# A language-model tower on eight cores: fifty TensorE products of zeros left out

**Trace summary.** The page is one execution under the profiler, slowest core; times in us unless marked ns, Lnnn a source line. Parts: engine busy times, 40 slices in busy tenths (PEclk is TensorE's granted clock), DMA queues, the critical chain, the costliest instruction groups (busy, mean ns, idle before and its releaser), DMA issues.

```text
span 292.7 us, 6065 instructions; the slowest of 8 cores (281.8 to 292.7 us)
## 1 busy us (share of the span) xinstructions
PE 266.8 (91%) x2068; PEld 175.3 (60%) x2068; DVE 218.3 (75%) x546; ACT 167.3 (57%) x262; POOL 169.2 (58%) x211
## 2 busy tenths in 40 slices
PE   8888749999999999999999999999999998978992
PEld 3466527875645445555766767576447665447892
DVE  6033238599988989688989885998995896676955
ACT  1136041251478837377667967726897867753870
POOL 4347403686456856535776655777783766746521
PEclk9999575999999996899999999999999999999999
DMA  5999961412401634411421252174133112000004
GB/s 129 124 94 179 105 82 43 140 38 91 143 6 52 203 68 114 155 28 48 142 82 22 67 177 56 46 174 132 31 122 118 42 51 74 3 1 2 0 2 143
DMA packets 19668, 24.35 MB, mean 83 GB/s; under 512 B 6853, under 2 KB 11030, under 8 KB 19638
## 3 DMA queue, kind: packets, MB, share of 16 engines
q1 hardware_dynamic: 17910, 19.64, 23.8%
q0 software_dynamic: 768, 2.75, 9.1%
q10 hardware_dynamic: 960, 1.57, 1.6%
HBM read 7.17 MB, written 2.20 MB: 32 GB/s over the span
## 4 chain that ended last, share of the span: by engine, by line
PE 50%; DVE 16%; DMA 13%; POOL 7%; issue 6%; ACT 3%; SPq 2%; ACTq 0%; DVEq 0%; POOLq 0%
DMA emb<-in_table,row_id 8%; PE ps_pv L465 8%; PE ps_L L575 3%; PE ps_L L520 3%; DVE ps_C L859 3%; PE ps_A L498 3%; PE ps_C L498 3%; DVE ps_B L859 3%; DMA inv_dram<-inv_sums 2%; PE ps_L L533 2%; PE ps_B L451 2%; PE ps_C L434 2%; ACT probs L653 2%; DVE ps_A L859 2%; PE ps_A L451 2%
## 5 line engine op out<-in xcount | busy, mean ns | idle before, releaser
L1010 POOL TENSOR_SCALAR_AFFINE_SELECT probs<-probs 128x512 f32<-128x512 f32 x64 | 41.4, 656 | 43.4 <-ACT probs L653 36.8
L465 PE MATMUL ps_pv<-probs,vx 128*17 128x128 f32 (+3 forms) x512 | 44.7, 449 | 0.7 <-POOL probs L1010 0.5
L859 DVE CUSTOM_DVE_ANT_0 ps_C<-ps_C,cst 128x512 f32<-128x512 f32 (+1 forms) x52 | 31.5, 646 | 4.2 <-PE ps_C L434 4.0
L653 ACT ACTIVATE probs<-ps_A 128x1024 f32<-128x1024 f32 (+2 forms) x34 | 30.1, 884 | 7.8 <-PE ps_A L451 7.6
L653 ACT ACTIVATE probs<-ps_B 128x1024 f32<-128x1024 f32 (+2 forms) x33 | 29.3, 887 | 7.2 <-PE ps_B L451 6.4
L653 ACT ACTIVATE probs<-ps_C 128x1024 f32<-128x1024 f32 (+2 forms) x29 | 25.3, 871 | 10.9 <-PE ps_C L451 7.6
L859 DVE CUSTOM_DVE_ANT_0 ps_B<-ps_B,cst 128x512 f32<-128x512 f32 (+1 forms) x44 | 27.5, 664 | 4.2 <-PE ps_B L434 4.2
L1018 POOL DMA_INDIRECT emb<-in_table,row_id x16 | 16.3, 1019 | 14.6 <-PE ps_B L486 7.6
L465 PEld LDWEIGHTS ps_pv<-probs,vx 128*17 128x17 f32 x512 | 10.2, 97 | 18.6 <-issue 8.6
L859 DVE CUSTOM_DVE_ANT_0 ps_A<-ps_A,cst 128x384 f32<-128x384 f32 (+1 forms) x32 | 18.9, 632 | 2.5 <-PE ps_A L434 2.3
L1048 POOL TENSOR_TENSOR hb<-h,bias_p 128x512 f32<-128x512 f32 x8 | 10.3, 1294 | 17.3 <-DVE bias_p L905 12.0
(11 more groups left out here) (356 smaller groups left out, 717.2 us busy)
## 6 DMA issues: line engine op xcount, KB each, us to landing
qs<-qk_hi SPq DMA_DIRECT2D x28, 128.0 KB, 2.6
ks<-qk_hi SPq DMA_DIRECT2D x28, 128.0 KB, 2.6
ks<-qk_lo SPq DMA_DIRECT2D x14, 128.0 KB, 2.6
qs<-qk_lo SPq DMA_DIRECT2D x14, 128.0 KB, 2.8
y<-y_raw SPq DMA_DIRECT2D x48, 32.0 KB
inv_rows<-inv_dram SPq DMA_DIRECT2D x12, 128.0 KB
out_h<-gate SPq DMA_DIRECT2D x6, 256.0 KB, 2.2
probs<-in_w_qkv SPq DMA_DIRECT2D x1, 768.0 KB, 6.0
```

The lines of the kernel that those rows point to most:

```text
L465: mm = pe.matmul(ps_pv[32 * hd:32 * hd + D + 1, P * sbk:T], vx[par][:, sbk, HG * g + hd, :], probs[sbk][:, hd % 2, hd // 2, :], start=(sbk ...
L653: act.activation(to, src, ACT.Exp, scale=SCALE).then_inc(emptied[SLOT[item, key]], 1)
L859: dve.tensor_tensor_reduce(out=src, in0=src, in1=mask[:, T - width:T], scale=1.0, scalar=LOWEST, op0=ALU.add, op1=ALU.max, accum_out=rowma ...
L1010: pool.affine_select(out=diag, in_=diag, compare_op=ALU.is_ge, fill=0.0, base=0, pattern=[[0, HG], [1, P]], channel_multiplier=-1).then_in ...
```

**Old kernel.**

| | before |
|---|---|
| time, median of three runs | 294.48 us (289.66, 294.48, 294.52) |
| the profiled execution: its own time, span of its slowest core | 294.4 us, 292.7 us (core 6) |
| spans of the eight cores | 281.8 to 292.7 us |
| TensorE products, busy | 266.8 us (91%), 2068 instructions |
| VectorE, ScalarE, GpSimd busy | 218.3 (75%), 167.3 (57%), 169.2 us (58%) |
| chain that ended last | TensorE 50%, VectorE 16%, DMA 13%, GpSimd 7%, issue 6% |

**Reference program.**

```python
h = tok_ref(x, t0, t1, t2, w0, w1, w2)        # x: 32 x 512 ids; rows of three tables, times their weights, to 256
h = h + attn_ref(layernorm(h), wq, bq, wk, bk, wv, bv, wp, bp)
h = h + ffn_ref(layernorm(h), W_r, W_k, W_v, mu_r, mu_k)

# attn_ref: 16 heads of 16, rotary q and k, causal
att = softmax(where(causal, einsum('bhtd,bhsd->bhts', q, k) / 4, -inf))
y = einsum('bhts,bhsd->bhtd', att, v).reshape(B, T, C) @ wp.T + bp

# ffn_ref
xr, xk = (mu * x + (1 - mu) * x_prev for mu in (mu_r, mu_k))
out = sigmoid(xr @ W_r.T) * (square(relu(xk @ W_k.T)) @ W_v.T)
```

**Patch.** All `fill` units are taken out of TensorE's list. They were 33 products in the head (before `R0.0`), 4 between `M4.0` and `M0.1`, 1 before `U3.3`, 4 around `U1.11`, and 8 in the tail. `warm.0` stays, and the other units of TensorE and the lists of the other engines are as they were.

```diff
     "pe": (
-        "warm.0 fill23.0@1 fill4.0@2 fill8.0@3 fill17.0@1 E0.0@B fill5.0@1 fill10.0@2 fill13.0@3 fill18.0@1 fill6.0@3 "
-        "E1.0@C h0.0@A E2.0@B E3.0@A fill11.0@3 fill7.0@3 h1.0@A fill3.0@1 E0.1@B fill9.0@2 fill12.0@2 x0.0@A fill19.0@3 "
-        "E1.1@L fill1.0@2 v0.0@C E2.1@B x1.0@A E3.1@L R0.0@C I0.0@L E0.2@B bias.0@A h0.1@C h1.1@A E1.2@C R1.0@B v1.0@A "
-        "I1.0@L E3.2@B h0.2@C x0.1@A x1.1@L E2.2@B M0.0@C M1.0@B M2.0@A h1.2@L M3.0@C M4.0@A fill25.0@1 M5.0@C "
-        "fill21.0@3 M0.1@B T.0@C R0.1@A M1.1@C I0.1@L U0.0@A M2.1@B M3.1@C U1.0@A v0.1@B M4.1@A v1.1@L M5.1@B U2.0@C "
...
-        "I0.2@L U0.3@C M3.4@B U1.3@A M4.4@C U2.3@B fill1.3@1 U3.3@A U4.3@B U5.3@C M5.4@A M0.5@C E0.3@L T.4@B M1.5@A V0.3 "
...
-        "M3.12@A U0.11@C M4.12@B V1.10 V2.10 V3.10 M5.12@A M0.13@C fill0.11@1 U1.11@B T.12@A z0.1@L U2.11@C U3.11@B "
-        "fill1.11@3 U4.11@C U5.11@A M1.13@B V0.11 M2.13@C z1.1@L M3.13@A U0.12@B V1.11 V2.11 V3.11 M4.13@A U1.12@B "
...
-        "U4.15@B U5.15@C V0.15 Y.14@A z0.2@L V1.15 V2.15 V3.15 Y.15@B z1.2@C fill5.16@1 Z1.3@A fill4.16@1 fill2.16@2 "
-        "p0.3@B fill0.16@1 p1.3@L r0.2@B r1.2@L z0.3@A z1.3@C fill1.16@3 k0.2@B r0.3@A k1.2@B r1.3@C k0.3@L o0.2@A "
...
+        "warm.0 E0.0@B E1.0@C h0.0@A E2.0@B E3.0@A h1.0@A E0.1@B x0.0@A E1.1@L v0.0@C E2.1@B x1.0@A E3.1@L R0.0@C I0.0@L "
+        "E0.2@B bias.0@A h0.1@C h1.1@A E1.2@C R1.0@B v1.0@A I1.0@L E3.2@B h0.2@C x0.1@A x1.1@L E2.2@B M0.0@C M1.0@B "
+        "M2.0@A h1.2@L M3.0@C M4.0@A M5.0@C M0.1@B T.0@C R0.1@A M1.1@C I0.1@L U0.0@A M2.1@B M3.1@C U1.0@A v0.1@B M4.1@A "
...
```

**Estimate beforehand.** The bound was taken to differ by stage: embedding gathers in the head, the chain for three middle products, a GpSimd wait in the tail. 294.5 - 1 + 1 + 1 gave about 295.5 us, range 290.5 to 301.

**Outcome.** Slower: a run takes 0.82% more time than it did.

The changed kernel took 294.77 us (median of 20 runs, 292.55 to 297.45 us), the kernel before 293.95 us (20 runs, 289.66 to 296.9 us). The ratio is 1.0082, 95% interval 1.0051 to 1.0113: slower by about 2.4 us. I give the medians of all runs beside the ratios.

What follows compares the result with a forecast made beforehand.

Steps and rivals of the forecast that it cites:

- the middle gains 1 us: Between head and tail: taking out the three products at 68.91 us, 0.75 us on the chain, counted as 1 us gained.
- the clock falls sooner in the head: Head: without the products the clock falls at about 12 us on every core, costing 1 us at most.
- the slowest core had paid for the later fall in the head already: Head: core 6 (292.7 us) already ran at 1.2 GHz after its idle stretch, even with the products in.
- the gather wait of 3.14 us: Head: TensorE idle 3.14 us until a gather landed, so ending earlier work sooner buys nothing; core 6's clock was low afterwards.
- About 1 us lost in the tail: Tail: a fall between 268.9 and 272.64 us would run part of the next 12.6 us of products at half speed.
- The strongest way to slower, 302 us: Clock stays down in the tail, 4.3 us lost, and the early fall delays the head by 4 us more.
- -1, +1 and +1 us: Forecast terms: 1 us gained in the middle, 1 us lost in the head, 1 us lost in the tail.

**Why the prediction was right in the total, and which step of it was wrong.**

The forecast was 295.5 us, hardly any change, and 294.77 us was measured against 293.95 us before; the ratio of the two is 1.0082 (interval 1.0051 to 1.0113). The main cause of that loss is that TensorE fell from 2.4 to 1.2 GHz more often in the middle and in the tail: with all fifty products out every core had a low stretch (one at 1.2 GHz) between 63 and 73 us where no core had one before, three had one at 209 to 216 us where none had, and seven of eight had one in the tail. On the mean core, the mean of the eight cores of the profiled execution, that cost 1.6 us from the first score products to the last transpose of attention output, and 1.4 us from there to the end. Of the 1.6 us about 1.2 us is the stretch at 63 to 73 us: the five cores whose only low stretch in the middle it was took 195.6 us there, and the seven cores without any before took 194.4 us. It is the activity that counts and not the place in the list: with all fifty products left in place and cut from 512 to 32 columns, the same low stretch came back on all eight cores.

- **That the middle gains 1 us was the step that failed.** The prediction priced the products of the middle at what they took on the chain of waits (0.75 us for three of them) and reckoned with no fall of the clock there. Neither half held. From the score products ahead of these three to the transposes of the row maxima behind them it took 1.62 us with them and 1.62 us without (core 3), since TensorE waited there for VectorE's row maxima anyway. And the clock, 1.00 on every core in that stretch before, was 0.86 on every core after. The middle lost 1.6 us instead. With only the four products at the end of the first group's score products put back, no core fell between 62 and 74 us. The clock row of the kernel before shows the clock with the products in it; that a stage stands at 2.4 GHz there doesn't say that it will without them.
- **That the clock falls sooner in the head, at about 12 us on every core, and that this costs at most 1 us, held in the profiled executions.** Eight cores fell between 10.8 and 13.7 us, four did before. The first score products started at 57.9 us on the mean core against 57.4 us. In four further kernels without the head's 33 products, other products put back, they started at 57.6 to 59.5 us; the two latest were measured on another chip, where the kernel before was not traced. The DMA engines were 97% busy from 8 to 30 us on the slowest core of either kernel, and TensorE then waited 4.32 us for a gather (3.14 us before): half-speed products filled time that was waited for anyway. With the head's 33 products put back alone the mean core still took 290.0 us over its runs, against 286.1 us with all fifty on the same chip and 289.7 us with all fifty out. With these 33 left out and the other 17 kept, the kernel took 293.33 us on that other chip, where the kernel before took 296.29 us (ratio 0.984, interval 0.977 to 0.991).
- **That the slowest core had paid for the later fall in the head already held.** The slowest core before reached its first score products at 61.8 us, the slowest after at 60.6 us. Before, the two slowest cores were low until 50 and 51 us; after, no core was low between 42 and 63 us. The late low stretch at 41 to 51 us of before's slowest core came not behind the gather wait of 3.14 us that the prediction named, but in a second wait, of 3.38 us, that ended at 41.5 us: in between, from 37 to 41 us, the clock was back at 2.4 GHz. The difference of the two slowest cores, 1.2 us, is -1.2 in the head, -0.2 in the middle and +2.6 us in the tail.
- **About 1 us lost in the tail, the chance of a fall counted in, was near the right size on the mean core.** It lost 1.4 us, 0.3 ahead of the first `k` product (the feed-forward product that waits for GpSimd) and 1.1 behind; from that product to TensorE's end the slowest core took 18.6 us where 16.0 us were taken before. With the tail's eight products put back alone that stage took 16.0 to 16.1 us on all eight cores.
- The strongest way to slower, 302 us, had the clock low in the tail for 8.6 us and a head delayed by 4 us. Low stretches of 6.8 us in the tail came on two cores and cost 2.5 us there; the late head did not come.

So the terms of the forecast, -1, +1 and +1 us, stand against +1.6, +0.5 and +1.4 us on the mean core, whose span grew by 3.4 us in place of 1. That the total came out so near was luck: the time is that of the slowest core, which lost less than the mean one (2.4 us by the ratio, 1.2 us between the two profiled executions), and the sum started 0.5 us high (294.48 us then, 293.95 us over 20 runs).

The Trainium skill, "TensorE: Matmul & The Clock Gate", Part 1, section "What's actually happening", says that "the default state is throttled, and activity releases the throttle". The kernel with all fifty products cut to 32 columns agrees: its granted clock was 0.86 from 62 to 74 us on every core, as with the products out. The same page, section "HAM oscillation — how this bites in real kernels", ties falls in the middle of a kernel to idle gaps at waits for data. Here the trace shows a fall without a long gap: in the 12 us ahead of it the longest idle time of TensorE was 0.92 us on the slowest core of the changed kernel and 0.91 or 0.92 us on the other seven, and TensorE of the slowest was busy at 86% of 62 to 74 us.

Open: why the kernel before took 293.27 us on one chip and 296.29 us on another, and so how much of the 1.6% gain without the head's products belongs to that chip; the kernel before was not traced on the second. Also open is why the slowest core lost less than the mean one over all runs: low stretches fall on different cores in every execution, and the spans of the eight cores before already spread over 10.9 us. The falls at 100 to 125 us came with every kernel, on one core with all fifty products and on one to six in the others, and weren't taken apart, nor were those at 209 to 216 us.

**What to carry to other kernels.**

Judge a filler product on TensorE by its stage: ask whether the engine would have waited in that place (then it costs nothing) and whether dense products follow that the chain runs through (then a fall of the clock costs real time). The same filler bought nothing here in the stage that waits for DMA, where slow products were mostly hidden. With eight cores and a clock that falls at different places in each, read stage times as the mean over all cores of the trace; the slowest core alone would have put the whole loss here into the tail.

**What the runs showed of the hardware that was not expected.**

- Four products of zeros, about 0.86 us in total, decided whether TensorE held 2.4 GHz from 62 to 74 us: with only these four put back the granted clock was 1.00 on all eight cores, with none it was 0.86 on all eight. With the head's 33 products kept and none of these, two of eight cores stayed at 1.00 there, both after 10.2 us at 1.2 GHz that ended at 47 and 50 us; with the tail's eight kept and none of these it was two again, after 3.4 us at 1.2 GHz that ended at 58 and 60 us.
- In the changed kernel one low stretch of 3.4 us behind the first `k` product made the 16.1 us from there to TensorE's end 17.4 us (three cores), and one of 6.8 us made it 18.6 us (two cores): where products follow each other on the chain, a low stretch cost somewhat over a third of its length (1.3 of 3.4, 2.5 of 6.8).
- On cores 0 and 1 of the changed kernel the granted clock was 0.81 for 7.6 us from 277 us on, neither of the two levels, and a pair of products took 0.44 us instead of 0.40. No cost is to be seen: the stage from the first `k` product to TensorE's end took 15.4 us on core 1, 16.1 us at full clock, as TensorE did not wait ahead of its last twelve products there (1.36 us on core 3 before). Core 1, three stretches of 1 us:

```profile
276.00:277.00 1.00, 1.00 (x11) 1.00 (x11) 1.00 (x2) 0.89 (x2) 0.00 (x0) 1.00 0.00 0
...
279.00:280.00 1.00, 1.00 (x9) 1.00 (x9) 0.65 (x2) 0.44 (x1) 0.27 (x1) 0.81 0.00 0
280.00:281.00 1.00, 1.00 (x10) 1.00 (x9) 0.00 (x0) 1.00 (x3) 1.00 (x1) 0.81 0.00 0
```

  The Trainium skill, "TensorE: Matmul & The Clock Gate", Part 1, section "Seeing it yourself", describes such a third level as a current limit that slows a whole die under dense products. The trace agrees in the level (0.81) and not in the reach: both cores are of one die, but the two other cores of that die show it nowhere, and no run here tested the cause.
- The same kernel before differed by 1% between two chips (medians 293.27 and 296.29 us).
